# Turning the next expert's rows among the blocks of the first product, with two buffers of turned rows

## The edit

In the layer without bias, tiles 0 to 3 of the next expert are turned right behind blocks 5, 7, 9 and 11 of the current expert's first product, on TensorE and on VectorE alike; tile 4 stays behind block 15. `rowsT` has two buffers that take turns by expert, and the copy waits for the expert before last instead of for the current one. In the biased layer the order stays as it was (`turn_at` is empty); only the buffer and the wait's number differ.

```diff
+    turn_at = {} if biased else {2 * j + 5: j for j in range(nrow - 1)}
...
-        rowsT = sb("rowsT", [P, KD, cap])
+        rowsT = sb("rowsT", [P, 2, KD, cap])
...
-            def turned(e):
-                for j in range(nrow):
-                    dve.wait_ge(rT_ps, e * nrow + j + 1)
-                    if e:
-                        dve.wait_ge(h_ps, e * NB)
-                    dve.tensor_copy(rowsT[:, :, j * rp:(j + 1) * rp],
-                                    bank[j % 2][:, 0:KD * rp].rearrange("p (k t) -> p k t", k=KD)).then_inc(rT_ok, 1)
+            def turned(e, j):
+                dve.wait_ge(rT_ps, e * nrow + j + 1)
+                if e >= 2:
+                    dve.wait_ge(h_ps, (e - 1) * NB)
+                dve.tensor_copy(rowsT[:, e % 2, :, j * rp:(j + 1) * rp],
+                                bank[j % 2][:, 0:KD * rp].rearrange("p (k t) -> p k t", k=KD)).then_inc(rT_ok, 1)
...
                         if todo and n > 2:
                             normalise_row(e + 1, todo.pop(0))
+                        if e + 1 < E_N and n in turn_at:
+                            turned(e + 1, turn_at[n])
                 for j in todo:
                     normalise_row(e + 1, j)
-                if e + 1 < E_N:
-                    turned(e + 1)
+                for j in range(nrow if e + 1 < E_N else 0):
+                    if j not in turn_at.values():
+                        turned(e + 1, j)
...
-            def turn_rows(e):
-                for j in range(nrow):
-                    pe.wait_ge(rN_ok, e * nrow + j + 1)
-                    if e * nrow + j >= 2:
-                        pe.wait_ge(rT_ok, e * nrow + j - 1)
-                    for k in range(KD):
-                        last = pe.transpose(...)
-                    last.then_inc(rT_ps, 1)
+            def turn_row(e, j):
+                pe.wait_ge(rN_ok, e * nrow + j + 1)
+                if e * nrow + j >= 2:
+                    pe.wait_ge(rT_ok, e * nrow + j - 1)
+                for k in range(KD):
+                    last = pe.transpose(...)
+                last.then_inc(rT_ps, 1)
...
                     for k in range(KD):
                         product = pe.matmul(bank[2 + n % 4][:, 0:half], w1[u][:, k, f * P:(f + 1) * P],
-                                            rowsT[:, k, q * half:(q + 1) * half],
+                                            rowsT[:, e % 2, k, q * half:(q + 1) * half],
                                             start=(k == 0), stop=(k == KD - 1))
                     product.then_inc(h_ps, 1)
-                if e + 1 < E_N:
-                    turn_rows(e + 1)
+                    if e + 1 < E_N and n in turn_at:
+                        turn_row(e + 1, turn_at[n])
+                for j in range(nrow if e + 1 < E_N else 0):
+                    if j not in turn_at.values():
+                        turn_row(e + 1, j)
```

More of the change, by code:

```diff
@@ L1021, in normalise_row @@
                                   ALU.subtract, ALU.mult).then_inc(rN_ok, 1)
-            def turned(e):
-                for j in range(nrow):
-                    dve.wait_ge(rT_ps, e * nrow + j + 1)
-                    if e:
-                        dve.wait_ge(h_ps, e * NB)
-                    dve.tensor_copy(rowsT[:, :, j * rp:(j + 1) * rp],
-                                    bank[j % 2][:, 0:KD * rp].rearrange("p (k t) -> p k t", k=KD)).then_inc(rT_ok, 1)
+            def turned(e, j):
[4 more added lines that the diff above has]
+                                bank[j % 2][:, 0:KD * rp].rearrange("p (k t) -> p k t", k=KD)).then_inc(rT_ok, 1)
             for j in range(nrow):
                 normalise_row(0, j)
-            turned(0)
+            for j in range(nrow):
+                turned(0, j)
             for e in range(E_N):
@@ L1060, in _ @@
         def _(pe):
-            def turn_rows(e):
-                for j in range(nrow):
-                    pe.wait_ge(rN_ok, e * nrow + j + 1)
-                    if e * nrow + j >= 2:
-                        pe.wait_ge(rT_ok, e * nrow + j - 1)
-                    for k in range(KD):
-                        last = pe.transpose(bank[j % 2][:, k * rp:(k + 1) * rp],
-                                            rowsN[:, j, k * P:(k + 1) * P], ident[0:rp, 0:rp])
-                    last.then_inc(rT_ps, 1)
-            turn_rows(0)
+            def turn_row(e, j):
[3 more added lines that the diff above has]
+                for k in range(KD):
+                    last = pe.transpose(bank[j % 2][:, k * rp:(k + 1) * rp],
+                                        rowsN[:, j, k * P:(k + 1) * P], ident[0:rp, 0:rp])
+                last.then_inc(rT_ps, 1)
+            for j in range(nrow):
+                turn_row(0, j)
             for e in range(E_N):
```

## What the kernel has to compute

```python
t = layernorm(x).reshape(-1, D)
probs = softmax(t @ Wr); idx = argmax(probs); pmax = max(probs)
pos = place of the token among those of its expert; kept = pos < cap      # cap = 640
disp = zeros(E * cap, D).at[flat].add(t * kept)
ein = disp.reshape(E, cap, D)
h = relu(einsum('ecd,edf->ecf', ein, W1))
eout = einsum('ecf,efd->ecd', h, W2).reshape(E * cap, D)
out = where(kept, eout[flat], t) * factor
x = x + out
```

## The kernel as it stood

| quantity | before |
| --- | --- |
| time, median of 3 runs | 3028.66 us (3026.42 to 3029.31) |
| time of the profiled execution | 3025.26 us |
| its span in the trace | 3023.4 us |
| TensorE busy, share of the span | 2863.1 us (95%) |
| VectorE busy | 1663.9 us (55%) |
| ScalarE busy | 1169.5 us (39%) |
| mean granted TensorE clock | 0.979 |
| first layer's experts in the trace | from about 1063 to 1341 us |

### One profiled run, no edit

How to read it: one execution, slowest core, us unless ns; L and a number is a source line. 1 busy time by engine, 2 the same in 40 slices (tenths; PEclk the granted TensorE clock), 3 DMA queues, 4 the chain that set the end, 5 groups by cost and what they waited for, 6 DMA issues and landing times. The chain is left out here.

```text
span 3023.4 us, 75789 instructions
## 1 busy us (share of the span) xinstructions
PE 2863.1 (95%) x32180; PEld 1819.9 (60%) x32180; DVE 1663.9 (55%) x3906; ACT 1169.5 (39%) x2019; POOL 469.4 (16%) x331
## 2 busy tenths in 40 slices
PE   5999999999999499997999999999999999999979
PEld 3777777778777377774444454544545445454556
DVE  3767676677676222224566546665466654656431
ACT  2433334333333100003555535555355553555322
POOL 1232333333433301110000000010000100001011
PEclk8999999999999799998999999999999999999979
DMA  6232333323332322204000001000000000000133
GB/s 186 47 61 51 60 54 57 61 54 63 65 64 51 122 79 89 87 16 112 1 1 1 1 5 38 1 13 1 24 19 1 6 1 29 1 1 1 70 100 103
DMA packets 354928, 135.78 MB, mean 45 GB/s; under 512 B 284490, under 2 KB 342709, under 8 KB 354593
## 3 DMA queue, kind: packets, MB, share of 16 engines
q1 hardware_dynamic: 335714, 98.85, 14.5%
q10 hardware_dynamic: 13120, 20.97, 2.1%
q0 software_dynamic: 5760, 11.12, 1.1%
HBM read 79.58 MB, written 55.28 MB: 45 GB/s over the span
## 5 line engine op out<-in xcount | busy, mean ns | idle before, releaser
L1340 ACT ACTIVATE at_E<-at_ring,at_ntop 128x1024 f32<-128x1024 f32 x512 | 570.9, 1115 | 722.5 <-DVE at_ntop L1439 722.3
L1439 DVE TENSOR_REDUCE at_ntop<-at_ring 128x1 f32<-128x1024 f32 x512 | 602.9, 1219 | 246.2 <-PE at_ring L1720 246.2
L1720 PE MATMUL at_ring<-m_rows,at_K 64*128 64x512 f32 x2048 | 510.2, 617 | 3.0 <-ACT at_E L1340 2.6
L1757 PE MATMUL at_mix<-at_E,at_Vs 128*64 128x512 f32 x2048 | 495.9, 605 | 0.0
L1720 PEld LDWEIGHTS at_ring<-m_rows,at_K 64*128 64x128 f32 x2048 | 176.7, 186 | 331.0 <-issue 167.4
L1676 PEld LDWEIGHTS at_ring<-m_w,m_w 128*128 128x128 f32 x1016 | 174.3, 191 | 203.8 <-issue 189.7
L1676 PE MATMUL at_ring<-m_w,m_w 128*128 128x256 f32 x1016 | 288.4, 407 | 0.6 <-ACT m_w L1322 0.6
L1757 PEld LDWEIGHTS at_mix<-at_E,at_Vs 128*64 128x64 f32 x2048 | 124.2, 136 | 181.2 <-issue 156.8
L1103 PE MATMUL m_bank<-m_w,m_hid 128*128 128x256 f32 (+1 forms) x896 | 198.5, 380 | 0.7 <-DVE m_hid L1043 0.7
L1446 DVE RECIPROCAL at_rsum<-at_esum 128x2 f32<-128x2 f32 x256 | 42.2, 165 | 273.4 <-ACT at_E L1340 269.1
L1103 PEld LDWEIGHTS m_bank<-m_w,m_hid 128*128 128x128 f32 (+1 forms) x896 | 158.0, 178 | 38.1 <-issue 7.1
(11 more groups left out here) (212 smaller groups left out, 4011.5 us busy)
## 6 DMA issues: line engine op xcount, KB each, us to landing
dl_g_blocks<-dl_G SPq DMA_DIRECT2D x64, 256.0 KB, 3.9
m_w<-L_ffn_W ACTq DMA_DIRECT2D x10, 1024.0 KB, 7.3
m_w<-L_ffn_w ACTq DMA_DIRECT2D x10, 1024.0 KB, 6.4
dl_t_blocks<-dl_TB SPq DMA_DIRECT2D x32, 256.0 KB, 2.2
slots<-dl_empty SPq DMA_DIRECT2D x25, 260.0 KB, 8.8
m_w<-L_ffn_W SPq DMA_DIRECT2D x6, 1024.0 KB, 9.8
m_w<-L_ffn_w SPq DMA_DIRECT2D x6, 1024.0 KB, 9.3
m_rows<-slots SPq DMA_DIRECT2D x8, 650.0 KB, 4.2
```

The costliest lines, as they stand in the source:

```text
L1340: act.activation(E[:, i], ring[(2 * g + h) % 3][:].rearrange("p i s -> p (i s)"), ACT.Exp, bias=ntop[:, i:i + 1], accum_out=esum[:, i:i + ...
L1439: dve.tensor_reduce(ntop[:, i:i + 1], ring[(2 * g + h) % 3][:].rearrange("p i s -> p (i s)"), AX.X, ALU.max, negate=True).then_inc(ntop_ok, 1)
L1720: last = pe.matmul(ring[(2 * g + h) % 3][:, q], K[HEAD[h], n % 2, t * P:(t + 1) * P], Q[HEAD[h], n % 2, q * 512:(q + 1) * 512], start=True ...
L1757: last = pe.matmul(mix[HEAD[h], q], Vs[:, i], E[:, i, q * 512:(q + 1) * 512], start=(t == 0), stop=(t == TB - 1))
```

## A guess before measuring

TensorE was taken to bound the kernel during the first layer's experts. Per transition, -1.58 us for the shorter gap plus 0.96 to 1.32 for four tiles, times seven, about -3 us, gave 3025.8 us, range 3022.0 to 3029.5.

## On the chip

Change in run time: -0.21%.

| quantity | before | after |
| --- | --- | --- |
| median of 12 runs | 3027.39 us (3023.80 to 3033.42) | 3021.99 us (3017.84 to 3026.26) |
| ratio, 95% interval | | 0.9979 (0.9971 to 0.9987) |
| span of the profiled execution | 3023.4 us | 3022.9 us |
| start of expert 0's first product | 1063.31 us | 1069.77 us |
| start of the last expert's second product | 1342.02 us | 1343.90 us |

The kernel became faster by 5.4 us by the medians. The ratio gives 0.21% or 6.4 us, with an interval of 3.9 to 8.8 us. The stage that the change touches became 4.58 us shorter. The two spans differ by 0.5 us only: in this pair of profiles the stage started 6.46 us later, with nothing changed in the work ahead of it, and what follows it took 2.4 us less.

The account below looks back on a forecast made before the run.

Parts of the forecast that it names:

- The gap behind block 15: Between block 15 and the second product: one tile left, VectorE's last relu sets the start, 0.85 us instead of 2.43.
- waits for copies: Between block 15 and the second product: TensorE idle until VectorE's copies end, 0.57 + 0.28 = 0.85 us of 2.43.
- The price of a tile among the blocks: Tiles moved into the first product: 0.24 to 0.33 us each, as a weight load may not hide; 0.96 to 1.32 for four.
- The sum: Per transition, -1.58 + 0.96 to 1.32 = -0.26 to -0.62 us; over seven, -1.8 to -4.3 us, about -3.
- Within 0.2%: Whole run: a time within 0.2% of the kernel before, given a chance of 0.84.
- The strongest way to the other side: In the first product, a moved tile breaks the stream of weight loads, costing 0.5 us: +0.42 us times seven, 3031.6 us.
- VectorE takes the copies without delaying a block: During the first product: VectorE has over 1.3 us free before each relu, so its copies hold up no block.

## Afterwards

### Why the prediction was right in its mechanism and wrong in its size

**The cause of the gain.** Before, TensorE turned five tiles of the next expert's rows behind the last block of the first product, into two PSUM banks in turn, and waited for VectorE's copies in between. That took 2.43 us in six of the seven transitions from an expert's first product to its second, and 2.49 us in the last. With the same order and a bank for each tile, so that no copy is waited for, these 2.43 us became 1.09 (five tiles of 0.22 us), and the stage, from expert 0's first product to the start of the last expert's second, fell from 278.71 to 269.78 us. So waiting for copies cost 1.34 us a transition. The change does away with these 1.34 us too, but it gives back about half: the one tile left behind block 15 takes 0.22 us of a gap of 0.84 us, and the other 0.62 us TensorE spends waiting for VectorE's last relu, which the five tiles used to cover; and the second product takes 0.07 us longer when it starts after a wait. 1.34 - 0.62 - 0.07 = 0.65 us a transition is what was gained. Two buffers alone, with the tiles where they were, left the stage at 278.69 us and the time at 1.0003 (0.9992 to 1.0013) of before.

**The gap behind block 15: right.** The prediction said that one tile would be left there, that VectorE's last relu, formerly hidden under the transposes, would then set the start of the second product, and that the gap would fall from 2.43 to 0.85 us. It fell to 0.84 us, and the relu ended the wait. The prediction called 0.85 of the 2.43 us waits for copies, the idle time that the trace shows; waiting cost 1.34 us, because the transposes ahead of a wait also run out before the next ones start: the records of two tiles there last 0.60 and 0.74 us, where two tiles in a stream hold TensorE for 0.44. The prediction's sum didn't use that term. That the relu sets the new gap is shown by three kernels: with no tile, one tile and two tiles behind block 15 the gap was 0.85, 0.84 and 0.84 us, and TensorE's idle time in it 0.67, 0.46 and 0.24 us.

**The price of a tile among the blocks: mis-sized, and this is the step that failed.** The prediction read 0.24 us for a tile from the last one before the second product, and added that a weight load of 0.19 us might not hide behind a short transpose: 0.24 to 0.33 us, 0.96 to 1.32 us for four. Measured is 0.22 us, 0.88 us for four. At its middle, 0.285 us a tile, the prediction's price is 1.8 us too high over seven transitions, and at its ends 0.6 and 3.1 us. The weight load does hide, and the 0.24 us was itself that of a tile restarted after a wait. Moving a fifth tile among the blocks made the stage 1.50 us longer, moving one out made it 1.53 us shorter, which is 7 x 0.22 us both times. The Trainium skill, "TensorE: Matmul & The Clock Gate", section "Wait — 56ns, not 53.3ns?", gives back-to-back matmuls as their columns over 2.4 GHz and about 2.5 ns more. A float32 record of 320 columns stands 0.269 us from the next in this trace, about twice the 0.136 us of that rule; by twice the rule, as an estimate, a transpose of 128 columns costs 0.11 us and a tile 0.22 us. The trace agrees.

**The sum.** Predicted were 0.26 to 0.62 us a transition, 1.8 to 4.3 us in all, about 3. The stage shows 278.71 - 274.13 = 4.58 us, or 0.65 a transition. The shorter gap, -1.59, and the four tiles among the blocks, +0.88, would make -0.71. The rest is a small term that the prediction left out: from the second product to the next first product it takes 17.34 us in the three kernels where the second product starts after a wait (1325.83 - 1308.49 after the change), and 17.27 us in six of the seven transitions before, where it follows the transposes directly (1249.98 - 1232.71). So the true saving lies just beyond the upper end of the sum.

**The time.** 3025.8 us was predicted, from 3022.0 to 3029.5, and 3021.99 measured. Besides the term above, the prediction started from a median of 3028.66 us of three runs, where twelve gave 3027.39: 1.3 us of the miss of 3.8 us are in the base. Another 1.7 us are the stage's, 4.6 us gained instead of 2.9, and the 0.8 us left over aren't explained; they are well inside the noise. The ratio's 6.4 us (3.9 to 8.8) hold the stage's 4.6 us; whether anything beyond the stage was gained isn't shown, as the starts of the stage in six profiles, with nothing changed in the layer's work ahead of the experts, lie between 1063.3 and 1071.3 us. "Within 0.2%" was given 0.84 and the measured ratio lies just past the bound, at 0.21%: with a sum reaching 4.3 us and a bound at 6 us, and a spread of single runs of some 8 us, that was too sure.

**The strongest way to the other side** was a broken stream of weight loads at 0.5 us a tile. It did not occur: no brackets of idle time stand at the tiles among the blocks, and the next block starts 0.22 us after each. That also bears out that VectorE takes the copies without delaying a block.

### What to carry to other kernels

Small work that an in-order engine does between two larger stages has two prices, its own time and the round trips to the engine that empties its buffers; measure both before moving it. Here moving the work hid the round trips, but took the tiles out from under a relu that must be waited for anyway, where two of them cost nothing: with three tiles moved instead of four, the stage was 1.53 us shorter still. Leaving all five tiles in place with a PSUM bank for each saved 8.93 us of the stage against the change's 4.58; the banks were free, as the blocks that use them had been emptied by then. Before moving work out of a gap, ask what else ends that gap, and leave behind as much as fits under it.

### What the runs showed of the hardware

Time saved while the granted clock is still low can be lost again. In the kernel with a PSUM bank for each tile, expert 0's tiles took 1.22 us less from the first transpose to the first product (2.94 us instead of 4.16), but its first product then took 1087.33 - 1067.50 = 19.83 us to the next transposes, against 1082.58 - 1063.31 = 19.27 us before. The windows of the clock show why (stretch, us, busy time and instructions of PE, PEld, DVE, ACT and POOL, granted clock, DMA share and GB/s), first of the kernel before:

```profile
1063.00:1065.00 2.00, 1.69 (x3) 1.18 (x4) 0.25 (x1) 0.00 (x0) 0.00 (x0) 0.50 0.98 308
1065.00:1067.00 2.00, 2.00 (x5) 1.34 (x4) 0.00 (x0) 0.44 (x1) 0.00 (x0) 0.50 0.00 0
1067.00:1069.00 2.00, 2.00 (x8) 1.33 (x8) 0.49 (x1) 0.22 (x1) 0.00 (x0) 0.94 0.00 0
```

and then of the kernel with a bank for each tile, whose first product started at 1067.50:

```profile
1068.00:1070.00 2.00, 2.00 (x5) 1.21 (x5) 0.00 (x0) 0.00 (x0) 0.00 (x0) 0.50 1.09 348
1070.00:1072.00 2.00, 2.00 (x6) 1.22 (x5) 0.00 (x0) 0.44 (x1) 0.00 (x0) 0.50 0.12 36
1072.00:1074.00 2.00, 2.00 (x8) 1.41 (x7) 0.49 (x1) 0.44 (x1) 0.00 (x0) 0.86 0.00 0
```

0.50 is the lower level, 1.2 GHz. After idle time of 32 us TensorE ran at it, first the transposes and then the product. By the shares 0.94 and 0.86 in the last rows, as an estimate, the clock rose at about 1067.2 us before and at about 1072.6 us in the other kernel. So the product ran at the lower level for 3.9 us before and for 5.1 us there, 1.1 us more at half the speed, which is the 0.56 us that came back of the 1.22. This is one profile of each. In the other four profiles, where expert 0's tiles wait for copies as before, the product took 19.2 to 19.4 us without the tiles among its blocks.

The same rise moves a single profile by about half of the 4.58 us that the change brings in the stage. Behind the experts TensorE is idle for 19.6 us, and the 24 records of the attention layer's first product took 7.79 us before and 5.42 us in the profile of after, by the timelines of TensorE of before and of after:

```profile
1383.30 7.79 PE L1676 MATMUL at_ring<-m_w,m_w 128*128 128x256 f32 x24 [0.57 <-ACT m_w L1322]
```

```profile
1385.08 5.42 PE L1684 MATMUL at_ring<-m_w,m_w 128*128 128x256 f32 x24 [0.56 <-ACT m_w L1330]
```

The windows of TensorE alone show the clock (stretch, us, busy time and instructions of PE, granted clock, DMA share and GB/s), of before:

```profile
1383.00:1385.00 2.00, 1.70 (x4) 0.50 1.04 374
1385.00:1387.00 2.00, 2.00 (x6) 0.50 1.12 330
1387.00:1389.00 2.00, 2.00 (x9) 0.72 1.66 29
```

and of after:

```profile
1382.90:1384.90 2.00, 1.62 (x8) 0.65 0.98 389
1384.90:1386.90 2.00, 1.82 (x9) 1.00 1.05 377
```

By these shares, as an estimate, the clock rose at about 1388.1 us in the profile of before, in the middle of the product, and at about 1384.3 us in that of after, before the product began at 1385.08; there TensorE had run nothing but transposes since its idle time. In the four other kernels the 24 records took 7.55 to 7.98 us, those with five and with three tiles among the blocks included, so this is not the change's doing. It is the 2.4 us by which the profile of after is shorter behind the stage. The Trainium skill, "TensorE: Matmul & The Clock Gate", section "What's actually happening", says that the number of matmuls at the lower clock varies from run to run; these traces agree, with 5.42 against 7.55 to 7.98 us for the same instructions.
